# Token numbers of the expert slots: scattered into memory by indirect transfers, in place of one-hots and slot matmuls

**Profile.** One profiled execution on the slowest core, in us unless ns is written; L12 is line 12 of the kernel. 1 busy time (PEld: TensorE's weight loads), 2 busy tenths in 40 slices (PEclk: granted clock), 3 DMA queues, 4 the chain that ended last, 5 costly groups with the idle time before them and its releaser, 6 DMA issues.

```text
span 1138.2 us, 19734 instructions
## 1 busy us (share of the span) xinstructions
PE 1019.3 (90%) x6151; PEld 939.3 (83%) x6151; DVE 908.2 (80%) x1428; ACT 731.4 (64%) x1147; POOL 560.7 (49%) x623
## 2 busy tenths in 40 slices
PE   0468898889889799999999999999999999999965
PEld 0367797778788699999999999999999999999942
DVE  6889999999975478887887888788788878878733
ACT  2636456555643467777877787787778777778620
POOL 5545454545322426455555645554754656555340
PEclk9978898898899999999999999999999999999987
DMA  8212203211221878999999899998999999999538
GB/s 293 63 38 75 77 24 90 76 58 37 58 91 51 298 224 268 268 277 276 266 272 280 266 270 268 279 271 268 278 267 271 275 271 263 280 271 270 135 46 314
DMA packets 83325, 228.29 MB, mean 201 GB/s; under 512 B 11232, under 2 KB 11360, under 8 KB 83168
## 3 DMA queue, kind: packets, MB, share of 16 engines
q1 hardware_dynamic: 58688, 168.85, 44.8%
q0 software_dynamic: 24608, 59.08, 23.5%
HBM read 188.22 MB, written 39.67 MB: 200 GB/s over the span
## 4 chain that ended last, share of the span: by engine, by line
PE 80%; DVE 11%; ACT 3%; issue 3%; POOL 1%; DMA 1%; DVEq 0%; SPq 0%; ACTq 0%; POOLq 0%
PE bank L1519 22%; PE bank L1532 14%; PE bank L1561 12%; PE bank L1563 8%; PE bank L1398 6%; PE bank L1383 6%; PE bank L1509 2%; PE bank L1460 2%; DVE pp L1057 2%; PE bank L1600 1%; PE bank L1541 1%; PE bank L1510 1%; DVE e2b L1060 1%; DVE d L1062 1%; DVE st L868 1%
## 5 line engine op out<-in xcount | busy, mean ns | idle before, releaser
L561 POOL DMA_INDIRECT y_rows<-rows,si x128 | 224.0, 1750 | 286.7 <-issue 207.2
L1519 PE MATMUL bank<-whi_gu,xp 128*128 128x352 f32 x1024 | 262.4, 329 | 0.0
L1191 DVE TENSOR_TENSOR wlo_gu<-raw_gu,whi_gu 128x1408 fp32r<-128x1408 f32 x126 | 203.8, 1618 | 31.3 <-ACT whi_gu L737 31.3
L1519 PEld LDWEIGHTS bank<-whi_gu,xp 128*128 128x128 f32 x1024 | 181.4, 189 | 0.0
L737 ACT ACTIVATE whi_gu<-raw_gu 128x1408 fp32r<-128x1408 f32 x126 | 170.2, 1377 | 0.8
L1532 PE MATMUL bank<-whi_gu,xp 128*128 128x352 f32 x512 | 164.8, 324 | 3.0 <-DVE xp L1269 3.0
L1519 PE MATMUL bank<-wlo_gu,xp 128*128 128x352 f32 x512 | 165.6, 323 | 0.0
L1532 PE MATMUL bank<-wlo_gu,xp 128*128 128x352 f32 x512 | 164.4, 322 | 0.0
L1561 PE MATMUL bank<-whi_d,hp 128*128 128x512 f32 (+1 forms) x384 | 157.3, 410 | 2.1 <-DVE rows L1307 2.1
L547 POOL DMA_INDIRECT xg<-hx_rows,gi x96 | 104.2, 1085 | 49.6 <-POOL gi L543 29.0
L1383 PE MATMUL bank<-hT_hi,sgu_hi 128*128 128x256 f32 (+1 forms) x384 | 112.5, 293 | 8.9 <-DVE th L881 8.8
(11 more groups left out here) (220 smaller groups left out, 2546.2 us busy)
## 6 DMA issues: line engine op xcount, KB each, us to landing
raw_gu<-in_wgu SPq DMA_DIRECT2D x126, 704.0 KB, 5.6
raw_d<-in_wd SPq DMA_DIRECT2D x64, 512.0 KB, 4.3
raw_d<-in_wd SPq DMA_DIRECT2D x64, 192.0 KB, 5.4
xall<-in_x SPq DMA_DIRECT2D x8, 512.0 KB, 4.1
v<-in_ctxv SPq DMA_DIRECT2D x8, 512.0 KB, 3.2
xall<-in_ctxt POOLq DMA_DIRECT2D x8, 512.0 KB, 5.5
hx_rows<-kn SPq DMA_DIRECT2D x8, 512.0 KB, 2.8
y_rows<-xall SPq DMA_DIRECT2D x8, 512.0 KB, 3.6
```

Source lines behind the costliest of these rows:

```text
L561: pool.indirect_dma_start(out=y_dram[:, :], out_offset=bass.IndirectOffsetOnAxis(ap=si[s][h][:, :], axis=0), in_=from_rows, in_offset=None ...
L1191: V.tensor_tensor(wlo_gu[s][:, n * k:n * (k + 1), :], raw_of(e, s)[:, n * k:n * (k + 1), :], whi_gu[s][:, n * k:n * (k + 1), :].bitcast(F3 ...
L1519: r = mm(GA[:, q, 0:M], part_a(xp[of], P, k, s, half), w[s][:, k, q * M:(q + 1) * M], start=(k == 0 and n == 0), stop=(k == DC - 1 and n = ...
```

**Timings so far.**

| what | before |
|---|---|
| time, median of 3 runs | 1139.83 us |
| profiled execution, its own time | 1139.81 us |
| its span | 1138.2 us |
| PE busy | 1019.3 us (90%) |
| DVE busy | 908.2 us (80%) |
| ACT busy | 731.4 us (64%) |
| POOL busy | 560.7 us (49%) |
| front, 200 to 280 us: PE / DVE / ACT / POOL busy | 69.97 / 76.46 / 44.44 / 41.23 us |
| chain of waits passes DVE L1125 (once a step) at | 200.94, 240.78, 280.71 us |
| mean granted TensorE clock | 0.956 |

**Task.**

```python
x = x + wkv(layernorm(x), ctx)                  # x: (8, 256, 512), a scan over 256 tokens
h = layernorm(x).reshape(2048, 512)
scores = softmax(h @ gate.T)                    # 64 experts
topk_w, topk_i = top_k(scores in the best 3 of 8 groups, 6)
flat = topk_i.reshape(-1)
oh = one_hot(flat, 64)
pos = sum(cumsum(oh, 0) * oh, -1) - 1           # place in its expert's list
slot = flat * 192 + minimum(pos, 191)
buf = zeros((64 * 192, 512)).at[slot].set(h[token])
out = silu(buf @ Wg) * (buf @ Wu) @ Wd          # per expert, 192 slots
y = sum(out[slot] * topk_w)
x = x + y + silu(h @ Sg.T) * (h @ Su.T) @ Sd.T  # shared expert
```

**Change tried.** VectorE's choice code, position times 64 plus expert plus 1, less one, is now used as the row of a table in memory (12288 rows of 4 bytes). For each of the six choices of each tile of 128 tokens, GpSimd issues one indirect transfer that writes 128 token numbers there: 12 transfers a batch, 96 in all. The table is filled beforehand with the numbers of unused rows. After the last transfer SP reads it back as indices. One-hots, the scaled one-hots, the slot matmuls and the decoding are gone.

```diff
-            def code_parts(j): ...   # 3 small VectorE operations
-            def choices(j): ...      # 2 is_equal, 128x384
-            def one_hot(j, t): ...   # 6 is_equal, 128x192
+            def slot_numbers(j):
+                dve.wait_ge(S["route_step"], ROUTE_STEPS * j + 16)
                 if any_yet(j):
+                    dve.wait_ge(S["placed"], 16 * NT * TOPK * j)
+                V.tensor_scalar(slots_u[:, :, :], c8[:, :, 0:TOPK], -1.0, None, ALU.add).then_inc(S["slots_ready"], 1)
...
-            def token_numbers(j): ...  # ScalarE, 4 operations, 128x384
-            def slots(j): ...          # TensorE, 12 matmuls, 128x192
...
+            def place(j, t):           # GpSimd
+                if t == 0:
+                    if any_yet(j):
+                        pool.wait_ge(S["placed"], 16 * NT * TOPK * j)
+                    else:
+                        pool.wait_ge(S["zero_out"], 128)
+                    hold(pool)
+                    nc.gpsimd.tensor_copy(token_u[:, :], tokid[:, bass.ds(NT * j, NT)]).then_inc(S["token_ready"], 1)
+                    pool.wait_ge(S["token_ready"], j + 1)
+                    pool.wait_ge(S["slots_ready"], j + 1)
+                    hold(pool)
+                for k in range(TOPK):
+                    pool.indirect_dma_start(out=slot_tab[:, :], out_offset=bass.IndirectOffsetOnAxis(ap=slots_u[:, t, k:k + 1], axis=0),
+                                            in_=token_u[:, t:t + 1], in_offset=None, bounds_check=TOK * EXP - 1,
+                                            oob_is_err=True).then_inc(S["placed"], 16)
...
                 if has_two_before(i):
                     add_y(i - 2, 0)
+                    place(i - 2, 1)
                 if some:
                     split(i - 1, 0)
...
                 if not is_last(i):
                     add_context(i + 1)
+                if some:
+                    place(i - 1, 0)
...
             front_steps(pool, step)
-            for m in range(4):
+            place(BATCH - 2, 1)
+            split(BATCH - 1, 0)
+            for t in range(NT):
+                place(BATCH - 1, t)
+            for m in range(1, 4):
                 split(BATCH - 1, m)
...
             store_gate(BATCH - 1)      # SP; the loads of experts 1 and 2 come after this
+            sp.wait_ge(S["placed"], 16 * NT * TOPK * BATCH)
+            sp.dma_start(gtab_a[:, :], slot_tab[0:SA * EXP, :].rearrange("(p e) o -> p (e o)", e=EXP)).then_inc(S["tab_in"], 16)
+            for h in range(2):
+                sp.dma_start(rest[h * SB:(h + 1) * SB, :],
+                             slot_tab[SA * EXP:CAP * EXP, :].rearrange("(p e) o -> p (e o)", e=EXP)).then_inc(S["tab_in"], 16)
...
+            for h in range(2):         # VectorE, now behind product(7, 5) and wlo(0, 0, 1)
+                at = slice(h * SB, (h + 1) * SB)
+                dve.wait_ge(S["tab_in"], 48)
+                r = V.tensor_copy(tval[at, :], rest[at, :])
```

More of the change, by code:

```diff
@@ L27 @@
 NEG = -1e38
-WKV_STEPS, ROUTE_STEPS = 3, 22
+WKV_STEPS, ROUTE_STEPS = 3, 18
 STAY, GONE = -3.0, -4.0
-ROUND = 12582912.0
 FAR = 40.0
@@ L43, in build @@
     y_dram = nc.dram_tensor("y_rows", (ROWS, D), F32, kind="Internal").ap()
+    slot_tab = nc.dram_tensor("slot_tokens", (TOK * EXP, 1), U32, kind="Internal").ap()
     ctx = ExitStack()
@@ L125, in build @@
         iota_e = sbf("iota_e", [P, EXP])
-        iota_ci = sbf("iota_ci", [P, CAP])
-        iota_c = sbf("iota_c", [P, CAP], BF16)
         tri = sbf("tri", [P, GROUPS, GROUPS])
-        pid1 = sbf("pid1", [P, 1])
         tokid = sbf("tokid", [P, BATCH * NT])
-        tileno = sbf("tileno", [P, BATCH * NT])
         nmx = sbf("nmx", [P, NT])
@@ L147, in build @@
         v8 = sbf("v8", [P, NT, 8])
-        i6 = sbf("i6", [P, NT, TOPK])
-        eq6 = sbf("eq6", [P, NT, TOPK, EXP], BF16)
         maskb = sbf("maskb", [P, NT, EXP], BF16)
@@ L153, in build @@
         lasts = sbf("lasts", [P, P])
-        posel = sbf("posel", [P, NT, TOPK])
         ovf = sbf("ovf", [P, NT, EXP])
[L156 to L162, removed]
+        tval = sbf("tval", [P, EXP])
+        tz = sbf("tz", [P, EXP])
+        unused = sbf("unused", [P, 2, EXP])
+        unused_u = sbf("unused_u", [P, 2, EXP], U32)
+        rest = sbf("rest", [P, EXP], U32)
+        slots_u = sbf("slots_u", [P, NT, TOPK], U32)
+        token_u = sbf("token_u", [P, NT], U32)
         lastr = sbf("lastr", [P, EXP])
@@ L228, in build @@
         ovf_ps = psum[7][:, P:2 * P]
-        TAB = psum[6][:, 0:CAP]
-        ids = T[0][:, P:2 * P].rearrange("p (h e) -> p h e", h=2)
         TR = bank[:, 0:2 * 512].rearrange("p (u c) -> p u c", u=2)
@@ L244, in build @@
             a_ready x_ready den_ready vb_done n_done z_done t_ready ln_ready r0_ready yT_ready y_tr ctx_in
-            shi_done slo_done sdhi_done sdlo_done hThi_ready hTlo_ready split_step split_done tile_step val_done
+            shi_done slo_done sdhi_done sdlo_done hThi_ready hTlo_ready split_step split_done tile_step
             stat2 rstd2_ready h_ready h_tr hT_ready gate_done mx_ready ex_ready mask_ready gw_ready pos_done
-            ovf_ready ovf_tr ovfT_ready onehot_ready tab_done
+            ovf_ready ovf_tr ovfT_ready slots_ready token_ready placed tab_in
             up_done th_ready hid_done down_done y_copied y_evac y_last
@@ L413, in _ @@
             sp.wait_ge(S["gw_out"], 16 * BATCH)
-            sp.wait_ge(S["zero_out"], 96)
+            sp.wait_ge(S["zero_out"], 128)
         @block.gpsimd
@@ L448, in _ @@
             nc.gpsimd.iota(iota_e[:, :], [[1, EXP]], base=1, channel_multiplier=0, **fl)
-            nc.gpsimd.iota(iota_ci[:, :], [[1, CAP]], base=0, channel_multiplier=0, **fl)
-            nc.gpsimd.iota(pid1[:, :], [[0, 1]], base=1, channel_multiplier=1, **fl)
             nc.gpsimd.iota(tokid[:, :], [[P, BATCH * NT]], base=0, channel_multiplier=1, **fl)
-            nc.gpsimd.iota(tileno[:, :], [[1, BATCH * NT]], base=0, channel_multiplier=0, **fl)
-            nc.gpsimd.iota(unused[:, :], [[SA, 2]], base=DUMP_ROW + 1, channel_multiplier=1, **fl)
+            nc.gpsimd.iota(unused[:, :, :], [[SA, 2], [0, EXP]], base=DUMP_ROW, channel_multiplier=1, **fl)
             nc.gpsimd.iota(lastr[:, :], [[1, EXP]], base=LAST_ROW, channel_multiplier=0, **fl).then_inc(S["consts"], 1)
@@ L474, in _ @@
                 pool.dma_start(y_dram[r:r + n, :], zrow[0:n, 0:D]).then_inc(S["zero_out"], 16)
+            nc.gpsimd.tensor_copy(unused_u[:, :, :], unused[:, :, :]).then_inc(S["consts"], 1)
+            pool.wait_ge(S["consts"], 3)
+            for h, n in enumerate(SLOTS):
+                pool.dma_start(slot_tab[h * SA * EXP:(h * SA + n) * EXP, :].rearrange("(p e) o -> p (e o)", e=EXP),
+                               unused_u[0:n, h, :]).then_inc(S["zero_out"], 16)
             def split(j, m):
@@ L567, in _ @@
             pool.wait_ge(S["gw_out"], 16 * BATCH)
-            pool.wait_ge(S["zero_out"], 96)
+            pool.wait_ge(S["zero_out"], 128)
             gather(0, 0)
@@ L617, in take_y @@
                 act.wait_ge(S["down_done"], NT * j + t + 1)
-                act.wait_ge(S["zero_out"], 96)
+                act.wait_ge(S["zero_out"], 128)
                 if any_yet(NT * j + t):
@@ L644, in softmax_exp @@
                 c.then_inc(S["ex_ready"], 1)
[L646 to L655, removed]
             def overflow(j):
@@ L671, in step @@
                     softmax_exp(i - 1)
-                if has_two_before(i):
-                    token_numbers(i - 2)
                 act.wait_ge(S["d3_ready"], i + 1)
@@ L728, in _ @@
             softmax_exp(BATCH - 1)
-            token_numbers(BATCH - 2)
             def whi(e, s, k):
@@ L804, in _ @@
                 silu(BATCH - 1, m)
-                if m == 2:
-                    token_numbers(BATCH - 1)
                 split(BATCH - 1, m - 1)
@@ L1017, in chosen_codes @@
                 r.then_inc(S["route_step"], 1)
-            def code_parts(j):
+            def slot_numbers(j):
                 dve.wait_ge(S["route_step"], ROUTE_STEPS * j + 16)
[L1022 to L1029, removed]
-                if any_yet(j):
[L1031 to L1035, removed]
+                if any_yet(j):
+                    dve.wait_ge(S["placed"], 16 * NT * TOPK * j)
+                V.tensor_scalar(slots_u[:, :, :], c8[:, :, 0:TOPK], -1.0, None, ALU.add).then_inc(S["slots_ready"], 1)
             def overflow(j):
@@ L1041, in count_tile @@
             def count_tile(j, t):
-                dve.wait_ge(S["route_step"], ROUTE_STEPS * j + 20 + t)
+                dve.wait_ge(S["route_step"], ROUTE_STEPS * j + 16 + t)
                 V.tensor_tensor(cum[:, :], cum[:, :], maskb[:, t, :], ALU.add).then_inc(S["route_step"], 1)
[L1045 to L1052, removed]
             def running_maximum(i):
@@ L1148, in step @@
                 route(chosen_codes)
-                route(code_parts)
-                route(choices)
+                route(slot_numbers)
```

(40 more changed lines are left out.)

**Predicted.** The prediction took the front's wait chain alternating between VectorE and TensorE, with GpSimd's norms and splits as links, as the bound: 1139.8 + 17 (six steps) + 9 (end of the front) = 1166 us, range 1148 to 1188.

**Outcome.** The edit cost 2.5% of the run time.

The kernel after takes 1167.01 us (median of 4 runs, 1163.64 to 1168.0), against 1139.16 us for the kernel before in the same comparison: ratio 1.025, 95% interval 1.023 to 1.027. It is slower by 27.9 us.

The account below looks back on a forecast made before the run.

Parts of the forecast that it names:

- The steps: 17 us over six: In the front, twelve added transfers make each of the six full steps about 43 us, 17 us more in all.
- The 3 us a step: Context transfer to second norm: 18 us transfers, some 10 us own GpSimd work; with 14.8 us for the rest, about 43 us.
- the norm behind the first six: In a front step, six transfers end at about 267 us, and the next keys' norm at 272.5 us, 3.5 us late.
- What was removed: Per step: VectorE one-hots 2.25 us and choices 1.05 us, TensorE slot matmuls 0.99 us; only the 0.99 us surely on the chain.
- The end of the front: 9 us: Last batch's twelve transfers delay three splits until 372 us; table read and gathers land near 388 us, adding about 9 us.
- The loads of experts 1 and 2: At the end of the front, these loads start 6 us later, inside the 9 us added there.
- The way to the other side: Transfers fit GpSimd's waits, steps lose 0.99 us, the front's end hides the read: 1135 us; faster given 0.07.

**Why the prediction came true, and which of its steps did not.**

The main cause of the loss is the time that GpSimd takes for the transfers, in an in-order queue ahead of work that other engines wait for. The parts below are measured between the subtractions that end the scans (the steps), and from the last of these to the first turn of gathered rows on TensorE (the end of the front). With all 96 transfers left out the last six steps took 232.8 us and the end of the front 58.3 us; with them 254.5 and 67.9 us. With the same 96 transfers moved into GpSimd's waits the steps took 234.7 us, and the kernel 1148.17 us, not 1167.01. So in the steps it is their place, not traffic in memory.

- **The time.** 1166 us was forecast, with 1148 to 1188 us as the range; 1167.01 us was measured. That it came within 1 us is in part luck, as errors of several terms cancelled.
- **The steps: 17 us over six.** Measured: 13.6 us in the profiled executions. Five steps of 43.3 us bear out the forecast of 43; the sixth, the last of the front, was counted as full too, and it is 1.9 us shorter than before (37.95 against 39.87). It has no next batch, so no norm of next keys to hold up. What was removed gives 1.1 us of that (38.76 us with no transfers at all); the other 0.8 us no run explains.
- **Which link binds.** The 3 us a step came from adding up all of GpSimd's work between the context transfer and the second norm, 28 us. The stretch took 29.0 us, but 2.8 of them are GpSimd waiting for the second norm's input, so the sum is not what binds, and the second six transfers seem hidden; no run left them out alone. The link is the norm behind the first six. It was forecast 3.5 us late (3.4 by the forecast's own times) and came 3.1 us late (14.1 us behind the context transfer, 11.0 before). The sum is the next limit close behind: with the norm put ahead of the six transfers, it ended 6.2 us sooner, and the step stayed at 42.9 us.
- **Inside that link two errors cancelled.** The six transfers were to end 8.9 us behind the context transfer; they ended 12.6 us behind it, since two of them took 2.88 and 3.05 us where the other four took about 1. The norm's own work was taken at 5.5 us and took 1.5 us, because VectorE's scans, beside which it had taken 6.9 us before, were over.
- **What was removed.** Only the slot matmuls, 0.99 us a step, were called sure. With the transfers left out, a step is 38.8 us against 40.1, so 1.3 us: right in kind. What the forecast left out is that VectorE, without its 3.3 us a step of one-hots and choices, had the norm's input ready 3 us sooner: with no transfers the norm ended 8.0 us behind the context transfer, not 11.0. So the six transfers held it up by 6.1 us, and only half of this shows against the kernel before. In the changed kernel VectorE then stood idle for 6.5 us at a stretch.
- **The end of the front: 9 us.** Measured 8.5 us. The twelve transfers of the last batch took 17.4 us, where 17.5 were forecast, and the three splits followed them. The down product, which needs these, began at 389.19 us, straight behind the third. The forecast ran its sum through the read of the table and the gathers; that path ended only a little later: TensorE stood idle for 1.4 us between the down product and the first turn at 401.72 us. With the last batch's twelve left out the end was 60.4 us, 7.4 less.
- **The loads of experts 1 and 2.** They were to start 6 us later. They were issued at 389.83 us, behind the read-back, where it was 366.36 before: 23.5 us later, 9.6 of them beyond the 13.9 us by which the last scan had moved. From the first turn to the end it took 760.3 us, 758.9 before. These 1.4 us are less than executions of one kernel differ by (4.4 us), and no run took them apart.
- **The way to the other side**, 1135 us with the transfers in GpSimd's waits and the read-back hidden. With the transfers moved into these waits a step took 39.1 us, so its first half is possible; but the end of the front, with the last batch's twelve still in one row, took 70.6 us.

The profiled executions differ by 23.8 us and the medians by 27.9; the profiled one of the kernel after was the fastest of its four.

**What to carry to other kernels.**

Before work is moved to an idle engine, look at what stands behind it in that engine's queue and who waits for it: GpSimd was busy for half of the span, and yet twelve transfers of 1.3 us cost a full step 4.5 us, or 0.6 us when set into its waits. Where several links lie close together, freeing one of them gains nothing: with the norm ahead of its six transfers, a step stayed at 42.9 us. A saving on a busy engine is worth only what the chain of waits passes through it: here 32 us less of VectorE work, and 16 us less of ScalarE work, gave about 9 us with the cost taken away. And at the end of a stage look at which of the things behind the transfers is waited for: the last batch's twelve took 17.4 us and cost 7.4, by the splits that stood behind them, while their landing, the read-back and the gather ran beside the down product and left TensorE idle for 1.4 us.

**What the runs showed of the hardware.**

An indirect transfer that writes 128 numbers of 4 bytes costs GpSimd as much as one that gathers 128 rows of 2304 bytes: 0.98 us and 0.30 us of issue, with 1.05 us and 0.30 us for the gather (medians of 96 each). With 576 times the bytes the price is nearly the same. The write lands 2.2 us (median) from its issue. The Trainium skill, Perfetto Trace Analysis, section "DMA Instruction — SWDGE (GPSIMD)", says that such an instruction's recorded end is that of writing the descriptors and not of moving the data; the trace agrees, with 0.98 us recorded and 2.2 us to landing.

The same transfer took 2 to 3 us where VectorE was in certain work. VectorE's timeline after, beside the rows of GpSimd above and at the end of the front:

```profile
271.05 2.27 DVE L1071 TENSOR_TENSOR_SCAN bb<-e1b,e2b 128x1028 f32<-128x1028 f32 x1
...
274.47 2.30 DVE L1076 TENSOR_TENSOR_SCAN aa<-e1b,e2bv 128x1028 f32<-128x1028 f32 x1
...
276.87 1.22 DVE L1083 TENSOR_TENSOR e<-e,bb 128x1024 f32<-128x1024 f32 x1
...
376.95 1.61 DVE L1171 TENSOR_TENSOR wlo_gu<-xall,whi_gu 128x1408 fp32r<-128x1408 f32 x1
...
380.71 1.61 DVE L1171 TENSOR_TENSOR wlo_gu<-xall,whi_gu 128x1408 fp32r<-128x1408 f32 x1
```

Beside the two scans the transfers took 2.88 and 3.05 us, and beside the two weight splits 2.09 us (from 377.33 us) and 2.17 us (from 381.01 us); between these two splits, at 379.72 us, one took 0.98 us. Each of these four slow ones ended 0.83 to 0.92 us behind the end of the VectorE operation beside which it had started (the first at 274.24 us, behind a scan that ended at 273.32). By this a transfer loses what is left of that operation, and another one fits: it started at 277.90 us, 0.19 us ahead of the end of the 1.22 us operation L1083, took 1.04 us, and so ended 0.85 us behind it. With the norm put first, the six transfers fell behind the scans and took 1.40, 1.01, 0.98, 1.50, 0.98 and 0.98 us, and now the norm's four small operations took 6.9 us beside the scans, not 1.5. The scans, the splits and L1083 each read two tensors from on-chip memory. The Trainium skill, GPSIMD Engine Reference, section "8. Key points", states that GpSimd shares its on-chip memory interfaces with VectorE and contends with instructions of two such inputs; the trace agrees, by these numbers. No run isolated it by changing VectorE's inputs alone.
